# Diffusion steps: some of the sums of product slots made by adding DMAs

**Profile.** The page is one execution under the profiler, slowest core; times in us unless marked ns, Lnnn a source line. Parts: engine busy times, 40 slices in busy tenths (PEclk is TensorE's granted clock), DMA queues, the critical chain, the costliest instruction groups (busy, mean ns, idle before and its releaser), DMA issues.

```text
span 466.4 us, 7059 instructions
## 1 busy us (share of the span) xinstructions
PE 441.0 (95%) x2370; PEld 349.5 (75%) x2370; DVE 377.0 (81%) x652; ACT 236.6 (51%) x584; POOL 113.6 (24%) x121
## 2 busy tenths in 40 slices
PE   0899989999998999999999999999999999999996
PEld 0776788888878999987566666666666689788884
DVE  5935986666667999969999999999999787565654
ACT  2546076777767997631231322223132256777874
POOL 4619602566650000000000000000000300556563
PEclk9999999999999999999999999999999999999999
DMA  8402000000000000000000000000000000000001
GB/s 254 108 1 92 0 1 2 1 1 0 0 0 0 3 1 0 1 0 1 0 0 1 0 0 0 0 0 0 1 1 0 1 1 1 0 19 17 17 17 34
DMA packets 6653, 6.75 MB, mean 14 GB/s; under 512 B 1044, under 2 KB 6111, under 8 KB 6311
## 3 DMA queue, kind: packets, MB, share of 16 engines
q1 hardware_dynamic: 6108, 6.24, 4.4%
q10 hardware_dynamic: 522, 0.21, 0.2%
HBM read 5.26 MB, written 1.18 MB: 14 GB/s over the span
## 4 chain that ended last, share of the span: by engine, by line
issue 68%; POOL 14%; PE 7%; ACT 6%; DVE 3%; DMA 1%; POOLq 1%; SPq 0%; DVEq 0%
POOL hlo L273 13%; PE B L930 3%; PE B L1042 1%; ACT fstack L358 1%; DMA X<-x_in 1%; PE B L1064 1%; DVE value L789 1%; ACT XN L349 1%; DVE stats L571 1%; ACT fpad L359 1%; ACT hA L469 1%; ACT fdhi L462 1%; PE B L945 0%; PE B L1038 0%; ACT whi L379 0%
## 5 line engine op out<-in xcount | busy, mean ns | idle before, releaser
L1150 PE MATMUL B<-prod,ident 128*128 128x384 f32 x320 | 108.5, 487 | 0.5 <-DVE prod L871 0.4
L273 POOL TENSOR_TENSOR hlo<-hs,hhi 128x384 fp32r<-128x384 f32 x72 | 74.9, 1046 | 94.3 <-ACT hhi L397 94.3
L697 DVE TENSOR_TENSOR hs<-hg,B 128x384 f32<-128x384 f32 x96 | 53.0, 554 | 48.6 <-POOL hlo L273 41.9
L1150 PEld LDWEIGHTS B<-prod,ident 128*128 128x128 f32 x320 | 60.0, 190 | 38.9 <-DVE prod L871 2.5
L406 ACT ACTIVATE hg<-B,b 128x384 f32<-128x384 f32 x96 | 55.6, 582 | 25.0 <-PE B L935 25.0
L264 POOL TENSOR_TENSOR wlo<-wraw,whi 128x2048 fp32r<-128x2048 f32 x2 | 9.1, 4536 | 230.7 <-DVE CT L888 230.7
L930 PE MATMUL B<-ident 128*128 128x128 f32 x436 | 55.3, 281 | 0.9 <-POOL X L327 0.9
L930 PEld LDWEIGHTS B<-ident 128*128 128x128 f32 x436 | 52.2, 195 | 2.0 <-POOL X L327 1.1
L1107 PE MATMUL B<-fstack,taps 128*128 128x384 f32 x288 | 52.9, 344 | 0.0
L1107 PEld LDWEIGHTS B<-fstack,taps 128*128 128x128 f32 x288 | 52.0, 188 | 0.0
L397 ACT CAST hhi<-hs 128x384 fp32r<-128x384 f32 x96 | 48.6, 506 | 3.6 <-DVE hs L697 2.5
(11 more groups left out here) (185 smaller groups left out, 814.1 us busy)
## 6 DMA issues: line engine op xcount, KB each, us to landing
wraw<-w_in SPq DMA_DIRECT2D x2, 1024.0 KB, 8.8
X<-x_in SPq DMA_DIRECT2D x6, 192.0 KB, 5.0
out<-X SPq DMA_DIRECT2D x6, 192.0 KB, 2.1
dft<-dft_in SPq DMA_DIRECT2D x1, 850.5 KB
syn<-syn_in SPq DMA_DIRECT2D x1, 567.0 KB
sel<-sel_in SPq DMA_DIRECT2D x1, 144.0 KB
b<-b_in ACTq DMA_DIRECT2D x1, 72.0 KB
ident<-ident_in ACTq DMA_DIRECT2D x1, 64.0 KB, 3.5
```

What stands on the lines that cost most here:

```text
L273: nc.gpsimd.tensor_tensor(hlo[:, e % 4, :], hs[:, e % 2, :], hhi[:, e % 4, :].bitcast(f32), SUB).then_inc(m["lo_pool"], 1)
L697: tt(hs[:, e % 2, :], hg[:, e % 2, :], B[6 + e % 2][:, 0:GN], MUL).then_inc(m["hs_ready"], 1)
L1150: ins = mmul(B[g][:, 0:GN], ident[:, :], pslot(c, k)[:, h:h + GN], start=False, stop=last)
```

**Old kernel.**

| | us |
|---|---|
| three runs | 468.55, 476.48, 476.49 |
| median | 476.48 |
| the profiled execution | 468.24 |
| its span, first to last instruction | 466.4 |

**Task.**

```python
def step(h, _):
    hxp = jnp.roll(h, -1, axis=2)
    hxm = jnp.roll(h, 1, axis=2)
    hyp = jnp.roll(h, -1, axis=3)
    hym = jnp.roll(h, 1, axis=3)
    h_xx = hxp + hxm - 2.0 * h
    h_yy = hyp + hym - 2.0 * h
    h_x = 0.5 * (hxp - hxm)
    h_y = 0.5 * (hyp - hym)
    h_new = h + DT * (Dx * h_xx + Dy * h_yy + u * h_x + v * h_y + f)
    return (h_new, None)
h, _ = jax.lax.scan(step, h, None, length=K_STEPS)
```

**Patch.** The sums of RIGHT into LEFT move from VectorE to DMAs that add into their destination. POOL issues them (`fold`), five a step, each over 128 x 768 fp32 in SBUF: RIGHT into LEFT for each pair, then HERE into LEFT for pair 0 and BELOW into ABOVE for pair 1. TensorE then adds three slots for each pair: LEFT, BELOW and ABOVE for pair 0, HERE, LEFT and ABOVE for pairs 1 and 2. VectorE keeps the sum of BELOW into ABOVE of pair 2. The second fold of pair 0 waits on POOL until the first has landed (`pd_side[0]`). The forces of pairs 0 and 1 come together at the head of TensorE's step, and each engine's order is written anew.

```diff
-SUMMED = (2,)
...
-        pd_col, pd_pair, pd_row = sem("pd_col"), sem("pd_pair"), sem("pd_row")
+        pd_col, pd_row = sem("pd_col"), sem("pd_row")
+        pd_side = [sem(f"pd_side{c}") for c in range(CH)]
+        pd_line0, pd_tall1 = sem("pd_line0"), sem("pd_tall1")
...
             moe_pool(0)
+
+            def fold(c, dst, src, done):
+                nc.gpsimd.dma_start(pslot(c, dst), pslot(c, src), accum_op=ADD).then_inc(done, 16)
+
+            def sides(k):
+                pool.wait_ge(pd_col, CH * k + 1)
+                fold(0, LEFT, RIGHT, pd_side[0])
+                pool.wait_ge(pd_col, CH * k + 2)
+                fold(1, LEFT, RIGHT, pd_side[1])
+                pool.wait_ge(pd_side[0], 16 * (k + 1))
+                fold(0, LEFT, HERE, pd_line0)
+                pool.wait_ge(pd_row, CH * k + 2)
+                fold(1, ABOVE, BELOW, pd_tall1)
+                pool.wait_ge(pd_col, CH * k + 3)
+                fold(2, LEFT, RIGHT, pd_side[2])
+
+            for k in range(STEPS):
+                sides(k)
             pool.wait_ge(pd_row, CH * STEPS)
             split_weights(1)
...
-                    def pair(c):
-                        dve.wait_ge(pd_col, i * G + (CH * s + c + 1))
-                        tt(pslot(c, LEFT), pslot(c, LEFT), pslot(c, RIGHT), ADD).then_inc(pd_pair, 1)
-
...
                     columns(0)
                     columns(1)
-                    pair(0)
                     rows(0)
-                    pair(1)
+                    rows(1)
                     if first and s == 0:
                         coefficients(4, 1)
                         coefficients(5, 1)
                         dve.wait_ge(ac_ready, CH)
                     columns(2)
-                    rows(1)
-                    pair(2)
                     rows(2)
...
-                    def pair(c):
-                        pe.wait_ge(pd_pair, i * G + (CH * s + c + 1))
-                        add(c, LEFT)
-
-                    def rows(c):
-                        pe.wait_ge(pd_row, i * G + (CH * s + c + 1))
-                        if c not in SUMMED:
+                    def side(c, last=False):
+                        pe.wait_ge(pd_side[c] if c else pd_line0, i * 32 + 16 * (s + 1))
+                        add(c, LEFT, last)
+
+                    def rows(c, last=False):
+                        if c == 1:
+                            pe.wait_ge(pd_tall1, i * 32 + 16 * (s + 1))
+                        else:
+                            pe.wait_ge(pd_row, i * G + (CH * s + c + 1))
+                        if c == 0:
                             add(c, BELOW)
-                        add(c, ABOVE, True)
-
-                    centre(0)
+                        add(c, ABOVE, last)
+
+                    force(0)
+                    force(1)
                     centre(1)
-                    pair(0)
                     rows(0)
-                    pair(1)
+                    side(1)
                     if first and s == 0:
                         pe.wait_ge(uv_ready, 2 * G)
                         keep_warm(18)
+                    force(2)
+                    side(0, True)
                     centre(2)
-                    rows(1)
+                    rows(1, True)
                     if final and s == 1:
                         mixed(0)
                         mixed(1)
-                    pair(2)
+                    rows(2)
                     if final and s == 1:
                         mixed(2)
                         mixed(3)
-                    rows(2)
+                    side(2, True)
```

More of the change, by code:

```diff
@@ L884, in rows @@
                         last = products(c, ABOVE, 2, -1, 0, 2 * WP)
-                        if c in SUMMED:
+                        if c == 2:
                             last.then_inc(pd_mul, 1)
-                            dve.wait_ge(pd_mul, i * (2 * len(SUMMED)) + (len(SUMMED) * s + SUMMED.index(c) + 1))
+                            dve.wait_ge(pd_mul, i * 2 + (s + 1))
                             last = tt(pslot(c, ABOVE), pslot(c, ABOVE), pslot(c, BELOW), ADD)
@@ L1152, in add, with force @@
                                 ins.then_inc(pd_sum, 1)
-                    def centre(c):
+                    def force(c):
                         for g in (2 * c, 2 * c + 1):
@@ L1158, in centre @@
                             mmul(B[g][:, 0:GN], identr[:, :], fdlo[:, gcol(g)], start=False, stop=False)
+                    def centre(c):
                         pe.wait_ge(pd_col, i * G + (CH * s + c + 1))
                         add(c, HERE)
-                    def pair(c):
-                        pe.wait_ge(pd_pair, i * G + (CH * s + c + 1))
-                        add(c, LEFT)
-                    def rows(c):
-                        pe.wait_ge(pd_row, i * G + (CH * s + c + 1))
-                        if c not in SUMMED:
+                    def side(c, last=False):
[7 more added lines that the diff above has]
+                        if c == 0:
                             add(c, BELOW)
-                        add(c, ABOVE, True)
-                    centre(0)
+                        add(c, ABOVE, last)
+                    force(0)
+                    force(1)
                     centre(1)
-                    pair(0)
                     rows(0)
-                    pair(1)
+                    side(1)
                     if first and s == 0:
```

**Outcome.** Change in run time: -3.7%.

The changed kernel takes 453.82 us in the median of 10 runs (447.53 to 455.1) against 476.48 us before (467.88 to 480.13), so its slowest run lies under the fastest of before. The ratio, over the runs of each kernel within 1.5% of its fastest, is 0.9625, with a 95% interval of 0.955 to 0.9699. Its profiled execution takes 447.89 us (span 446.1), that of before 468.24, so 20.35 us less.

What follows compares the result with a forecast made beforehand. TensorE bounds the diffusion at 16.28 us a step, VectorE close under it at 16.02. Nine steps each losing 2.38 us take 21.4 from 468.24, giving 446.8, so 447 us; 8-in-10 range 442 to 480.

Steps and rivals of the forecast that it cites:

- Both engines must be relieved together: Diffusion steps: cutting TensorE or VectorE alone is worth almost nothing; cutting both is worth up to 2.58 us a step.
- TensorE 13.70, VectorE 13.41: Each engine's own us per diffusion step after the change, from 16.28 with 8 of 44 adds gone and 16.02 less three sums.
- L = 4.55: Time in us from a fold's wait being met to its landing: 3.95 for the transfer plus 0.6.
- the lone rows' rate: Lone transfers in the old trace, 192 KB in 2.0 us and 1024 KB in 4.8, giving 3.95 us for 768 KB.
- That 0.6: Estimated us added to a fold's 3.95 for the issue through POOL and for a neighbour still in flight.
- Pair 0's loop of 4.8 + 2L: From columns(0) through two serial folds to the next columns(0): 13.9 us, narrowly setting the step over TensorE's 13.70.
- I follow three loops from step to step: Step loops: pair 0's two folds 13.9 us, pair 2 12.7, pair 1's BELOW as good as the same as pair 2.
- the tail of 2.11: End of each loop: a pair's last add and ACT's copy of its last group, 2.11 us, alike for all pairs.
- Where the wait shows: Sign if pair 0's loop sets the pace: DVE waits for ACT before columns(0), PE waits before pair 0's adds.
- Nine steps of 2.38: Nine diffusion steps each lose 16.28 - 13.9 = 2.38 us, 21.4 in all; the first counts as unchanged.
- the serial folds: Rival: pair 0's two folds cost too much. Landing 5.2 to 6.27 us (or POOL waiting): same, 0.16; above: slower, 0.13.
- DVE and POOL: Rival: issuing folds holds VectorE's two-SBUF-operand products, deciding from 0.57 us a fold; 488 us at 1.01, chance 0.09.

Runs made afterwards that it cites:

- Each half alone: Against the changed kernel: only the three RIGHT-into-LEFT folds kept, 478.83 us; only the folds of pair 0's HERE and pair 1's BELOW kept, 475.49 us.
- once nothing held it: Changed kernel with plain copies in place of the adding DMAs (sums left out) and pair 2's force ahead of the rows: 452.53 us, step 13.69.
- where it stood alone: Changed kernel with pair 2's force added ahead of the adds of rows(0), except in the first step: 453.66 us, median of 4, step 13.86.
- with copies: Changed kernel with its five adding DMAs a step made plain copies, so the sums are left out: 445.54 us, step 13.89.

**Why the prediction held, and where a step failed.**

The forecast was 447 us for the profiled execution; it took 447.89.

- **Both engines must be relieved together**: held. Each half alone leaves the diffusion within 2.5 us of where it was (174.20 and 170.64 against 171.71).
- **TensorE 13.70, VectorE 13.41**: TensorE's was measured at 13.69, once nothing held it. VectorE's shows in step 2 of the changed kernel, where nothing holds it yet: 12.53 us from its first product (223.01) to the sum of CT (235.54), and 0.87 for that sum, 13.40.
- **L = 4.55**: measured 4.47 for the first fold, hand-over on POOL included, and 4.60 for the second; 9.07 for the 9.1 of the sum. The parts also came out: the 3.95 for two operands read at the lone rows' rate against 3.9 for a fold that is alone, 0.3 until POOL's row, and 0.7 where a fold is close ahead (4.57 from row to landing). That 0.6 fitted the hand-overs of the first fold and the neighbour of the second alike is luck; and the text had at most two folds in flight, where there are three at times (that of 273.52 is issued before that of 269.97 has landed). The lower bound of 2.65, for one operand, is what a copy takes (2.6); that the second operand's bytes are the cause of the rest, no run shows.
 The Trainium skill's price (DMA: Bandwidth & Descriptors, section "Anatomy of one DMA — SWDGE (gpsimd) path") gives an estimate of 2.9 us for 384 KB; the copy's 2.6 lies near it, and the adding DMA's 3.9 to 5.6 does not.
- **Pair 0's loop of 4.8 + 2L sets the end**: its length held (13.9 predicted, 13.90 in the changed kernel, 13.87 where it stood alone). That it alone sets the end did not. The step that failed is "I follow three loops from step to step": all three had a fold in them. The loop from `rows(0)` through PE's eight adds and the force of pair 2 to ACT's last copy has none, and is 13.90 as well. The prediction had its pieces (`rows(0)` waits for all six groups, 1.29 for a slot, 0.69 for a force) and did not add them up. By these prices it comes to 1.75 + 7 x 1.29 + 0.69 + 2.11 + 2 x 0.05 = 13.68 (the eighth add is in the tail of 2.11), as good as PE's 13.70, so it would have passed for just hidden. The other 0.2 is half in PE's first add behind the wait, whose next row starts 0.43 us behind it for 0.32, and half in the copies of pair 2's last group, which carry a border row (282.94 to 283.67, 0.73 us for the 0.62 of the tail that the prediction had alike for all pairs). It cost nothing in the time, since the two loops are equal; but with it unseen, a cheaper fold was thought worth 1.8 us by way of the step, and with copies the step stayed at 13.89. The 1.29 us that the copies' diffusion did lose came by another way, mostly from the last step.
- **Where the wait shows**: foretold was PE waiting ahead of pair 0's last add and DVE ahead of `columns(0)`; in the changed kernel PE waits ahead of `rows(0)`.
- **Nine steps of 2.38, and a first step unchanged**: the sum of 21.4 against 21.32 measured is partly luck. The first step, to the first product of step 2, went from 21.22 (203.44 to 224.66) to 18.62 (204.39 to 223.01), 2.60 less and not 0: it was VectorE's, and lost its three sums, 3 x 0.87. The middle went from 128.27 to 111.00, 17.27 less, where eight steps of 2.38 are 19.0: before, VectorE's products came 16.03 apart (128.27 / 8) with PE falling behind, so a window between products did not show PE's 16.28. The rest, from step 10's first product on, went from 22.22 to 20.77.
- **Rivals**: the serial folds stayed under their edge of 5.2 us, but for the second one of the last step (5.6); the run with the second fold 2.0 us later shows the price beyond it, 15.25 a step. DVE and POOL do not exclude each other here: pair 2's product at 273.14 takes 2.55 us, as it did before, while POOL issues a fold at 273.52 for 0.86 us, longer than the 0.57 from which a hold would have decided.
 The Trainium skill's rule (SBUF — State Buffer, section "Who interferes with whom") limits the contention to a GpSimd instruction that reads SBUF; that making the descriptors of a DMA takes the write interface is an inference there. By the two, issuing a DMA leaves VectorE's products alone, and the 2.55 us agrees.

**What to carry to other kernels.**

When engines hand a state round, add up every loop from step to step, those without the new operation too: the pace is the longest of them, and cutting one alone shows little when a second lies 0.03 us under it. Two engines that are both full must be relieved in one edit; either half alone measures as nothing. An adding DMA inside SBUF can take over a sum whose operands are ready some 4.5 us before it is needed, and when several share a queue, each wait in that queue delays those behind it, and each fold ahead in flight keeps the next one back.

**What the runs showed of the hardware.**

- Adding costs the DMA half as much again as copying: 128 x 768 fp32 lands in 3.9 us alone for 2.6, and POOL's row is 0.86 us for 0.54 (the plain copies' rows). The bytes on record are the same. What differs is the packets, 144 a fold for 80, and the time of the 16 DMA engines. From the DMA view of the changed kernel and then of the copies (packets, MB, share of 16 engines' span), 24.4% of 446.1 us over 50 folds is 2.2 us for each, and 11.4% of 443.7 us over 50 copies 1.0:

```profile
q0 software_dynamic: 7200, 19.66, 24.4%
...
q0 software_dynamic: 4000, 19.66, 11.4%
```

- Folds in flight together land about that 2.2 us apart, in their order: in the step shown, those issued at 269.97, 271.55, 273.52 and 275.99 land at 273.90, 276.12, 278.34 and 280.52. So a fold lands 3.9 us after its row, or some 2.2 us behind the fold ahead of it, whichever is later; one issued behind it does not hold it up (4.02 us with two on its heels). A delay of 0.54 us on POOL therefore cost nothing, and one of 1.98 cost 1.38. Five folds at 2.2 us are 11 of the 13.9 us of a step (an estimate; the window's DMA share is 0.78).
